# Attention keys turned by one transpose per sequence and regrouped through memory

**Profile.** How to read it: one execution, slowest core, us unless ns; L and a number is a source line. 1 busy time by engine, 2 the same in 40 slices (tenths; PEclk the granted TensorE clock), 3 DMA queues, 4 the chain that set the end, 5 groups by cost and what they waited for, 6 DMA issues and landing times.

```text
span 1267.7 us, 19119 instructions
## 1 busy us (share of the span) xinstructions
PE 1214.0 (96%) x6224; PEld 627.9 (50%) x6224; DVE 813.0 (64%) x1422; ACT 627.1 (49%) x1122; POOL 285.8 (23%) x405
## 2 busy tenths in 40 slices
PE   3777999999999999999999999999999999999998
PEld 1442545545455554645545464554546455454543
DVE  4564767666666666666767666676666666765532
ACT  1454455464555556464554545545454554545332
POOL 3232222222122322122232222223212122221100
PEclk9897999999999999999999999999999999999999
DMA  8775824425252342525335252533525244251000
GB/s 224 176 151 92 165 85 129 130 88 166 72 156 88 123 137 79 170 67 154 99 112 148 75 163 72 150 109 101 154 75 157 84 142 117 93 150 43 1 34 34
DMA packets 91329, 144.66 MB, mean 114 GB/s; under 512 B 12768, under 2 KB 24032, under 8 KB 91232
## 3 DMA queue, kind: packets, MB, share of 16 engines
q1 hardware_dynamic: 87968, 140.30, 37.0%
q0 software_dynamic: 3264, 3.15, 3.0%
HBM read 85.20 MB, written 50.33 MB: 107 GB/s over the span
## 4 chain that ended last, share of the span: by engine, by line
PE 92%; DMA 3%; DVE 2%; issue 1%; SPq 1%; ACT 1%; ACTq 0%; DVEq 0%
PE bank L711 18%; PE bank L687 18%; PE bank L695 17%; PE bank L653 14%; PE bank L616 5%; PE bank L593 5%; PE bank L630 5%; PE bank L634 4%; PE bank L544 2%; DMA kbd<-kT 2%; PE bank L559 2%; PE bank L669 1%; PE bank L603 1%; SPq L212 1%; DVE negmax L855 1%
## 5 line engine op out<-in xcount | busy, mean ns | idle before, releaser
L447 ACT ACTIVATE gate<-bank 128x512 bf16<-128x512 f32 x256 | 152.4, 595 | 292.4 <-PE bank L687 291.0
L855 DVE TENSOR_REDUCE negmax<-bank 128x4 f32<-128x512 f32 x256 | 174.2, 690 | 189.4 <-PE bank L593 189.3
L687 PE MATMUL bank<-xqT,wg 128*128 128x512 bf16 x1024 | 264.1, 380 | 0.0
L695 PE MATMUL bank<-xqT,wg 128*128 128x512 bf16 x1024 | 262.8, 379 | 0.1
L711 PE MATMUL bank<-wl,act_raw 128*128 128x512 fp8e4 x1024 | 250.3, 381 | 0.0
L905 DVE TENSOR_TENSOR act_raw<-bank,gate 128x512 fp8e4<-128x512 f32 x256 | 174.5, 683 | 47.0 <-PE bank L695 41.2
L413 ACT ACTIVATE probs<-bank 128x512 f32<-128x512 f32 x256 | 138.8, 591 | 122.0 <-PE bank L616 122.0
L317 POOL TENSOR_TENSOR attn_lo<-attn,attn_hi 128x512 fp32r<-128x512 f32 x64 | 83.6, 1306 | 353.3 <-ACT attn_hi L427 353.3
L593 PE MATMUL bank<-kbd,xT_hi 128*128 128x512 f32 x256 | 139.8, 546 | 21.6 <-DMA kbd<-kT 13.8
L695 PEld LDWEIGHTS bank<-xqT,wg 128*128 128x128 fp8e4 x1024 | 100.1, 98 | 121.1 <-ACT probs L413 0.6
L711 PEld LDWEIGHTS bank<-wl,act_raw 128*128 128x128 fp8e4 x1024 | 88.0, 98 | 117.2 <-issue 31.8
(11 more groups left out here) (60 smaller groups left out, 1429.5 us busy)
## 6 DMA issues: line engine op xcount, KB each, us to landing
qT<-hi_scratch SPq DMA_DIRECT2D x128, 256.0 KB, 3.7
x_t<-in_x SPq DMA_DIRECT2D x64, 256.0 KB, 2.8
hi_scratch<-xT_hi SPq DMA_DIRECT2D x64, 256.0 KB, 2.0
lo_scratch<-xT_lo SPq DMA_DIRECT2D x64, 256.0 KB, 2.1
qT<-lo_scratch SPq DMA_DIRECT2D x64, 256.0 KB, 3.2
kbd<-kT SPq DMA_DIRECT2D x256, 64.0 KB, 2.4
out<-out_t SPq DMA_DIRECT2D x64, 256.0 KB, 2.1
ctx_t<-in_ctx SPq DMA_DIRECT2D x16, 256.0 KB, 3.0
```

The lines of the kernel that those rows point to most:

```text
L447: nc.scalar.activation(gate[t % 2][:], g_bank[t % 2][:], ACT.Gelu_apprx_tanh).then_inc(gelu_done, 1)
L687: mm = nc.tensor.matmul(g_bank[m % 2][:], wg8[:, 0, c, m * P:(m + 1) * P], xqT[q % 2][:, c, :], start=(c == 0), stop=(c == KC - 1))
L695: mm = nc.tensor.matmul(f_bank[m % 2][:], wg8[:, 1, c, m * P:(m + 1) * P], xqT[q % 2][:, c, :], start=(c == 0), stop=(c == KC - 1))
L855: nc.vector.tensor_reduce(negmax[s % 2][:].rearrange("p (j g) -> p g j", j=J)[:, g, :], b[:].rearrange("p (j t) -> p j t", j=J), AX.X, ALU ...
```

**Starting point.**

- time, median of 3: 1268.13 us (1268.05 to 1270.4)
- profiled execution, its own time: 1269.3 us
- its span: 1267.7 us, mean granted TensorE clock 0.991
- TensorE busy: 1214.0 us (96%)
- VectorE busy: 813.0 us (64%)
- ScalarE busy: 627.1 us (49%)
- GpSimd busy: 285.8 us (23%)
- DMA, mean: 114 GB/s
- chain that ended last: TensorE 92%, DMA 3%, VectorE 2%

**Reference program.**

```python
def _L0_xattn_ref(q, k, v, Wc, bc):        # 16 heads, 4 groups, head of 32
    qh = q.reshape(b, s, 4, 4, 32).transpose(0, 2, 3, 1, 4)
    kh = k.reshape(b, s, 4, 32).transpose(0, 2, 1, 3)
    vh = v.reshape(b, s, 4, 32).transpose(0, 2, 1, 3)
    scores = jnp.einsum('bghsd,bgtd->bghst', qh, kh) * scale
    probs = jax.nn.softmax(scores, axis=-1)
    out = jnp.einsum('bghst,bgtd->bghsd', probs, vh)
    out = out.transpose(0, 3, 1, 2, 4).reshape(b, s, D_MODEL)
    return out @ Wc.T + bc

x = x + _L0_xattn_ref(_layernorm(x), ctx, ctx, Wc, bc)
x = x + _L0_ffn_ref(_layernorm(x), w_gating, w_linear)   # gelu(x@w0) * (x@w1) @ w2
```

**Modification.** The context of a sequence (128 x 128) is turned as it is, by one transpose, so that the bank holds all four groups in 128 rows. ScalarE copies the high part out of the bank (`key_hi`), VectorE subtracts it from the bank (`key_lo`). Both are stored to scratch in memory. From there the groups are brought into `kbd` (four reads of the high part) and into `kT` (the high part twice, the low part once), in pieces of 128 values. SyncE gets five more issues per sequence, and waits for the stores. `kT` is no longer written by ScalarE, and the scores wait for the three reads. The subtraction stands at a later slot of VectorE than before, ahead of the slot's gating product.

```diff
 
     hi_scratch = nc.dram_tensor("hi_scratch", [R, P, D], F32, kind="Internal").ap()
     lo_scratch = nc.dram_tensor("lo_scratch", [R, P, D], F32, kind="Internal").ap()
+    khi_scratch = nc.dram_tensor("khi_scratch", [R, P, S], F32, kind="Internal").ap()
+    klo_scratch = nc.dram_tensor("klo_scratch", [R, P, S], F32, kind="Internal").ap()
 
     es = ExitStack()
     with es:
...
         xn = sb("xn", [P, D], F32)
         xT_hi = [sb(f"xT_hi{i}", [P, D], F32R) for i in range(R)]
         xT_lo = sb("xT_lo", [P, D], F32R)
-        ks = [sb(f"ks{i}", [P, G, 3, HD], F32) for i in range(2)]
+        key_hi = [sb(f"key_hi{i}", [P, S], F32R) for i in range(2)]
+        key_lo = [sb(f"key_lo{i}", [P, S], F32R) for i in range(2)]
         kT = [sb(f"kT{i}", [P, G * S], F32R) for i in range(R)]
         kbd = [sb(f"kbd{i}", [P, J, G, S], F32R) for i in range(2)]
         qT = [sb(f"qT{i}", [P, J, G, S], F32R) for i in range(R)]
...
         qlo_in = [sem(f"qlo_in{i}") for i in range(R)]
         qhi_out = [sem(f"qhi_out{i}") for i in range(R)]
         qlo_out = sem("qlo_out")
-        kshi_done, kslo_done, kt_done, kT_done = map(sem, ("kshi_done", "kslo_done", "kt_done", "kT_done"))
+        kt_done, khi_done, klo_done = map(sem, ("kt_done", "khi_done", "klo_done"))
+        khi_out = [sem(f"khi_out{i}") for i in range(2)]
+        klo_out = [sem(f"klo_out{i}") for i in range(2)]
+        kT_in = [sem(f"kT_in{i}") for i in range(R)]
         kbd_in = [sem(f"kbd_in{i}") for i in range(2)]
         mx_done, max_done, nt_done, nT_done = map(sem, ("mx_done", "max_done", "nt_done", "nT_done"))
         neg_in = [sem(f"neg_in{i}") for i in range(2)]
...
                 sp.dma_start(qT[s % R][HD:2 * HD].rearrange("d j g t -> d j (g t)").bitcast(F32),
                              lo_scratch[s % R].rearrange("(j d) c -> d j c", j=J)).then_inc(qlo_in[s % R], 16)
 
+            def keys_hi(s):
+                sp.wait_ge(khi_done, s + 1)
+                if s >= R:
+                    sp.wait_ge(sc_done, G * (s - R) + G)
+                sp.dma_start(khi_scratch[s % R], key_hi[s % 2][:].bitcast(F32)).then_inc(khi_out[s % 2], 16)
+
+            def keys_lo(s):
+                sp.wait_ge(klo_done, s + 1)
+                if s >= R:
+                    sp.wait_ge(sc_done, G * (s - R) + G)
+                sp.dma_start(klo_scratch[s % R], key_lo[s % 2][:].bitcast(F32)).then_inc(klo_out[s % 2], 16)
+
             def keys_spread(s):
-                sp.wait_ge(kT_done, s + 1)
+                sp.wait_ge(khi_out[s % 2], 16 * (s // 2 + 1))
                 if s >= 2:
                     sp.wait_ge(mx_done, G * (s - 2) + G)
                 for j in range(J):
-                    sp.dma_start(kbd[s % 2][j * HD:(j + 1) * HD, j].rearrange("d g t -> d (g t)").bitcast(F32),
-                                 kT[s % R][0:HD, :].bitcast(F32)).then_inc(kbd_in[s % 2], 16)
+                    sp.dma_start(kbd[s % 2][j * HD:(j + 1) * HD, j].bitcast(F32),
+                                 khi_scratch[s % R].rearrange("(g d) t -> d g t", g=G)).then_inc(kbd_in[s % 2], 16)
+
+            def keys_back(s):
+                sp.wait_ge(khi_out[s % 2], 16 * (s // 2 + 1))
+                for r in (0, 1):
+                    sp.dma_start(kT[s % R][r * HD:(r + 1) * HD].rearrange("d (g t) -> d g t", g=G).bitcast(F32),
+                                 khi_scratch[s % R].rearrange("(g d) t -> d g t", g=G)).then_inc(kT_in[s % R], 16)
+                sp.wait_ge(klo_out[s % 2], 16 * (s // 2 + 1))
+                sp.dma_start(kT[s % R][2 * HD:KR].rearrange("d (g t) -> d g t", g=G).bitcast(F32),
+                             klo_scratch[s % R].rearrange("(g d) t -> d g t", g=G)).then_inc(kT_in[s % R], 16)
 
             def maxima(s):
                 sp.wait_ge(nT_done, s + 1)
...
             for j in range(STEPS):
                 if filled(j):
                     queries_hi(j)
+                    keys_hi(j)
                     queries_lo(j)
+                    keys_lo(j)
                 if j < R:
                     load_x(R + j)
                 if j == 1:
...
                     if j == 0:
                         sp.wait_ge(c_pool, 5)
                     keys_spread(j)
+                    keys_back(j)
                 if filled(j - 1):
                     maxima(j - 1)
                 if R <= j < 2 * R:
...
                         if m in (3, 6, 9, 12):
                             queries_lo(a + m // 3 - 1)
                             queries_hi_back(a + m // 3 - 1)
+                            keys_hi(a + m // 3 - 1)
+                            keys_lo(a + m // 3 - 1)
                         if m in (5, 8, 11):
                             queries_lo_back(a + m // 3 - 1)
-                        if m in (3, 6, 12):
-                            keys_spread(a + {3: 0, 6: 1, 12: 2}[m])
+                        if m in (4, 7, 12):
+                            keys_spread(a + {4: 0, 7: 1, 12: 2}[m])
+                        if m in (5, 8, 11):
+                            keys_back(a + m // 3 - 1)
                         if m == 13:
                             queries_lo_back(a + 3)
                             maxima(a)
+                            keys_back(a + 3)
                     keys_spread(a + 3)
                     maxima(a + 1)
                 for i in range(R):
...
                 nc.scalar.activation(xT_hi[s % R][:], q_bank_of(s)[:], ACT.Copy).then_inc(qhi_done, 1)
 
             def keys_hi(s):
-                if s % R == 0:
-                    act.wait_ge(ctx_ld[s // R % 2], 16 * (s // R // 2 + 1))
+                act.wait_ge(kt_done, s + 1)
                 if s >= 2:
-                    act.wait_ge(kt_done, s - 1)
-                nc.scalar.activation(ks[s % 2][:, :, 0:2, :].bitcast(F32R),
-                                     ctx_t[s // R % 2][:, s % R, :].rearrange("p (g d) -> p g d", g=G).unsqueeze(2)
-                                     .broadcast_to([P, G, 2, HD]), ACT.Copy).then_inc(kshi_done, 1)
-
-            def keys_turned(s):
-                act.wait_ge(kt_done, s + 1)
-                if s >= R:
-                    act.wait_ge(sc_done, G * (s - R) + G)
-                nc.scalar.activation(kT[s % R][0:KR, :], k_bank_of(s)[0:KR, :], ACT.Copy).then_inc(kT_done, 1)
+                    act.wait_ge(khi_out[s % 2], 16 * (s // 2))
+                nc.scalar.activation(key_hi[s % 2][:], k_bank_of(s)[:, 0:S], ACT.Copy).then_inc(khi_done, 1)
 
             def exp(s, g):
                 act.wait_ge(sc_done, G * s + g + 1)
...
                     act.wait_ge(o_done, s - 1)
                 nc.scalar.activation(y16[s % 2][:], d_bank[s % 2][:], ACT.Copy).then_inc(y_done, 1)
 
-            keys_hi(0)
             for j in range(STEPS):
                 if filled(j):
                     queries_hi(j)
-                if filled(j + 1):
-                    keys_hi(j + 1)
                 if first_quad(j - 6):
                     turned(j - 6)
+                if filled(j):
+                    keys_hi(j)
                 if filled(j - 2):
                     exp(j - 2, 0)
                     exp(j - 2, 1)
-                if filled(j):
-                    keys_turned(j)
                 if j == 2:
                     for c in range(J):
                         weights_hi(c)
...
                         attn_high(b + 3)
                     if quad(n + 2) and m in (2, 5, 8, 11):
                         queries_hi(a + m // 3)
-                    if quad(n + 2) and m in (0, 3, 6, 9):
-                        keys_hi(a + m // 3)
+                    if quad(n + 2) and m in (3, 6, 9, 12):
+                        keys_hi(a + m // 3 - 1)
                     if quad(n):
                         gelu(n * MC + m)
-                    if quad(n + 2) and m in (3, 6, 9, 12):
-                        keys_turned(a + m // 3 - 1)
                     if quad(n + 1) and m in (5, 8, 11, 14):
                         widen(b + m // 3 - 1)
                     if quad(n + 1) and m in (7, 10, 13):
...
                 mm.then_inc(qt_done, 1)
 
             def keys_turned(s):
-                pe.wait_ge(kslo_done, s + 1)
+                if s % R == 0:
+                    pe.wait_ge(ctx_ld[s // R % 2], 16 * (s // R // 2 + 1))
                 if s >= 1:
-                    pe.wait_ge(kT_done, s)
+                    pe.wait_ge(klo_done, s)
                 if filled(s) and s >= 6:
                     pe.wait_ge(xqT_done, s - 5)
                 if s % R == 0 and s >= FILL:
...
                     pe.wait_ge(xqT_done, s - R)
                 if s % R >= 2 and s >= FILL:
                     pe.wait_ge(xqT_done, s - R - 1)
-                for g in range(G):
-                    mm = nc.tensor.transpose(k_bank_of(s)[0:KR, g * S:(g + 1) * S],
-                                             ks[s % 2][:, g].rearrange("p a d -> p (a d)"), ident_f[:])
-                mm.then_inc(kt_done, 1)
```

(26 more changed lines are left out.)

**Outcome.** Run time went down by 0.67%.

| | before | after |
|---|---|---|
| time, median of 7 | 1268.31 us (1266.25 to 1274.02) | 1260.04 us (1258.81 to 1264.35) |
| ratio, 95% interval | | 0.9933 (0.9914 to 0.9953) |
| span of the profiled execution | 1267.7 us | 1257.9 us |
| mean granted TensorE clock | 0.991 | 0.982 |

What follows compares the result with a forecast made beforehand. From about 126 us on TensorE was taken to bound the kernel, in the fill the latency of the key spread. 1268.1 - 20.5 (transposes) + 8 (fill) = 1255.6 us, range 1245 to 1266.

Steps and rivals of the forecast that it cites:

- 20.5 us gained in the steady part: Steady part: cutting four key transposes to one saves TensorE 18 to 24 us over 56 sequences; 20.5 us taken.
- 8 us lost in the fill: Fill: more packets and five more issues per sequence lengthen each of four chain links by about 2 us.
- main cause: Steady part, bound by TensorE: three fewer key transposes per sequence, worth 0.33 to 0.42 us, wholly on the path.
- shorter copies of ScalarE: ScalarE's 0.41 and 0.58 us key copies become one smaller copy; ScalarE was said to have slack.
- weight loads in the timeline: Steady part: a group of four transposes holds TensorE 0.57 us by its weight loads, against 0.44 us in the chain.
- VectorE had slack: VectorE's key subtraction stays, and VectorE was said to have slack, so no cost was counted.
- In the steady part the detour has slack.: Steady part: the added transfers of keys cost nothing, since keys are turned five slots ahead of first use.
- likeliest case: Whole kernel: 20.5 us gained in the steady part, 8 us lost in the fill, 1255.6 us; faster 0.84.
- worst case: Fill 3 to 4 us more per sequence; keys or row maxima late, 1 us for 14 periods: about 1290 us; slower 0.10.
- four links: Fill: four links of the chain of waits, each lengthened by about 2 us, 8 us together.

**Why the prediction was right, and what it had wrong.**

Some words first: the fill is the stretch in which the first eight sequences pass the attention alone, a period is what comes after it, each with the feed-forward of four sequences (16 slots for its first half, then the second) beside the attention of later ones. SyncE issues the transfers.

The forecast was 1255.6 us, from 20.5 us gained in the steady part and 8 us lost in the fill; measured were 1260.04 us, 0.9933 of before (0.9914 to 0.9953). Direction, range and main cause held. The gain was sized too high: 14 periods at 1.17 us are 16.4 us. The loss came out near the forecast by luck: it was 2.0 us in the fill and 4.5 us in the first period behind it, where the forecast had none.

- **Main cause, shown.** The kernel got faster since the key transposes of a sequence hold TensorE, which bounds the steady part, for 0.11 instead of 0.44 us. With the four transposes put back and the rest of the change kept, a period rose from 73.16 to 74.43 us and the kernel took 1277.68 us, 0.6% more than before, where the change took 0.7% less. The shorter copies of ScalarE had no part in it: they stayed in that run.

- **The gain's size.** The forecast put three transposes at 0.33 to 0.42 us and took a value inside, 20.5 us for 56 sequences. The lower end was right: the chain shows 0.33 us, which makes 18.5 us for 56 sequences. The weight loads in the timeline (0.57 us for four) were the wrong row: they begin at 386.7 us, while the chain of waits gives TensorE to the group before until 387.1 us. What an engine's stream loses is read from the chain, or from the start of one group to the start of the next. The Trainium skill, in "TensorE: Matmul & The Clock Gate", section "Part 4: PE-mode transpose", gives a 128x128 transpose in bf16 about 275 ns in the context of a kernel. The records of float32 transposes here are close to that (0.27 us in a steady period, a mean of 284 ns), but that is the length of one record; in a row each costs 0.11 us.

- **0.15 us per period given back.** Four times 0.33 us make 1.32 us, and the period fell by 1.17 us. In slot 9 the attention's output projection waits for a residual sum of the same slot, and VectorE does the key subtraction (0.28 us) ahead of it, so that this projection begins 0.2 us later against its neighbours than before (2.15 instead of 1.95 us behind the matmul for row maxima). The forecast said that VectorE had slack; its share of 64% hid that it ends the wait in this one slot. Moving the subtraction behind the residual gave the 0.2 us back, and lost 0.7 us in slot 12, where the input transposes wait for the bank that the subtraction reads: 1266.56 us. So VectorE's order is squeezed from both sides, and subtracting first is the better of the two.

- **"In the steady part the detour has slack."** True for 13 periods, where TensorE showed no wait longer than 0.6 us, and wrong for the first. There the DMA engines are still taken by the loads of the feed-forward's weights that GpSimd issues (56% of their time from 118 to 144 us, against 13% for SyncE's transfers; much the same before), and the first query store took 6.9 us to land (5.7 us before). SyncE, whose order now holds five more issues per sequence and the waits for its own key stores, fell behind, where before it did not: row maxima ready at 172.0 us went out at 175.5 us. TensorE stood 3.1 us for them, and 1.8 us for a residual that VectorE did late, since it had waited 2.5 us, three operations earlier, for the late store of the low queries before it could write the next ones. With the waits for the own stores taken away and every issue kept, the first period took 73.1 instead of 77.7 us, and the kernel 1255.4 us. So the loss needs these waits. With the three reads into `kT` left out, and the wait ahead of them, it took 73.1 us too, and the kernel 1256.1 us; the wait and the issues were not told apart there. That is 4.5 us, and the forecast had none of it in its likeliest case; late row maxima stood only in its worst case, in every period.

- **The fill.** The forecast saw four links in which TensorE waits for the spread of the keys, and 2 us more for each, since smaller pieces, more packets ahead of them and five more issues would make it late: 8 us. Measured were 2 us in the profiled executions (about 3.5 us if the rest of the medians' difference is put there). The step that failed is the four links: only two spreads stand in the chain of waits after, of 4.8 and 6.5 us, where four of 6.0 to 8.4 us stood before. Nor do the smaller pieces land much later. In the steady part the spread in 512-byte pieces lands no later than the one in 2 KB pieces (median 2.0 us, 2.3 us before); in the fill, behind a fuller queue, it lands at a median of 6.5 instead of 5.9 us. The Trainium skill, in "DMA: Bandwidth & Descriptors", section "Specifications", gives 512 bytes as the least transfer for full rate. The steady part fits that, but the source changed too, from an on-chip tile to memory. What makes the 2 us stays open. The fill ended at 132.4 us without waits for own stores, at 133.4 us without the reads into `kT`, at 134.9 us without VectorE's subtraction, and at 130.8 us with four transposes, against 129.9 us before and 131.9 us after. None of the three things left out brought the fill back by itself. Left are the two stores, the spread and the granted clock. The clock was lower in every profile of the changed kernel: 0.62 to 0.71 from 40 to 60 us, 0.91 before; and the run with four transposes, whose fill is the shortest of them, has the highest clock from 60 to 80 us, 0.81 against 0.67 to 0.73. That the two go together shows no cause. One profiled execution of each is little against such differences: with VectorE's order changed in the periods alone, the fill ended 0.7 us later, at 132.6 us.

**What to carry to other kernels.**

Price an instruction on a full engine by what the chain of waits gives it, not by the length of its record: a removed transpose with a record of 0.28 us gave 0.11 us. When work moves from an engine to transfers, look at the issuing engine's order in the busiest period, not the usual one: in an order that is worked off one by one, a wait for an own store holds up everything behind it, also what another engine needs at once (here row maxima, 3.5 us late). A slot in which a partly idle engine ends a wait is a bound of its own, so look there before adding to it.

**What was not expected of the hardware.**

Four times the packets for the same spread, read from another source, cost nothing in landing time in the steady part: 64 KB in 512-byte pieces from memory landed in 2.0 us, in 2 KB pieces from the on-chip tile in 2.3 us, and SyncE issued four of them in 1.8 us instead of 2.4 us. A key store of 64 KB, issued right behind two query reads of 256 KB each, took a median of 4.0 us from issue to landing in the steady part.
